# A gated cross-attention and ternary feed-forward block on 8 cores: the mask as a VectorE addition, and new orders on every engine

### Which function is being tuned?

```python
# x (32,100,512); ctx (32,361,512); mask (32,361) bool, True = may be attended; w1, w3 (1365,512); w2 (512,1365)
def attention(hidden, memory, mask):
    scores = jnp.einsum('bsd,bmd->bsm', hidden, memory) / sqrt(512)
    scores = jnp.where(mask[:, None, :], scores, -1e30)
    out = jnp.einsum('bsm,bmd->bsd', softmax(scores), memory)
    return jnp.where(jnp.any(mask, axis=-1)[:, None, None], out, 0)

def ternary_quant(w):
    s = jnp.mean(jnp.abs(w))
    return jnp.clip(jnp.round(w / s), -1.0, 1.0) * s

def ffn(x, w1, w3, w2):
    w1q, w3q, w2q = map(ternary_quant, (w1, w3, w2))
    g = silu(jnp.einsum('bsd,hd->bsh', x, w1q)) * jnp.einsum('bsd,hd->bsh', x, w3q)
    return jnp.einsum('bsh,dh->bsd', g, w2q)

x = x + tanh(g_xattn) * attention(layernorm(x), ctx, mask)
x = x + tanh(g_ffn) * ffn(layernorm(x), w1, w3, w2)
```

### Which lines change?

The mask was turned into a row of 0 and -1e30 on one partition, and a one-row product wrote it to the PSUM bank before the products of the scores added to it. Now the mask is loaded to 100 partitions, GpSimd makes the same values for all of them in 32 bits, and VectorE adds them to the scores while it takes the maximum; the sums go to `prob` in SBUF, where exp reads and overwrites them. The PSUM bank of the scores is free after the maximum and not after exp. The mask's load moves from ScalarE's queue to SyncE's. The norm 2 of entry 1 is computed on GpSimd. All sums of w1 are on ScalarE. In the feed-forward stage the four products with x2hi now go ahead of the four with x2lo, and each kind waits for its own semaphore. The last of the three context tiles is loaded with its used rows alone (rounded up to 16) for entries 1 to 3. All lists of steps and the order of the loads are new; the number of early fill products goes from 32 to 28. The diff, cut to its core:

```diff
--- before.py
+++ after.py
@@ -28,54 +28,55 @@
 
 
 LOAD_STEPS = [
-    ("x", 0), ("cn", 0, 0), ("cn", 0, 1), ("cn", 0, 2), ("x", 1), ("cT", 1), ("x", 2), ("cn", 1), ("cn", 2), ("x", 3),
-    ("cT", 3), ("cn", 3), ("w1", 0), ("w1", 1), ("w1", 2), ("w1", 3), ("w1", 4), ("w3", 0), ("w3", 1), ("w3", 2),
-    ("w3", 3),
+    ("x", 0), ("cn", 0, 0), ("cn", 0, 1), ("cn", 0, 2), ("x", 1), ("mask", 0), ("cT", 1), ("x", 2), ("x", 3), ("cn", 2),
+    ("w1", 4), ("cT", 3), ("w1", 3), ("cn", 1), ("w1", 1), ("w1", 0), ("cn", 3), ("w1", 2), ("w3", 0), ("w3", 3),
+    ("w3", 2), ("w3", 1),
 ]
 PE_STEPS = [
-    ("fill", 10, 1), ("mask", 0), ("gates", 0), ("mask", 1), ("x1T", 0), ("cTT", 0), ("cTT", 1), ("fill", 4, 1),
-    ("cTT", 2), ("scores", 0, 0, 2, 0, 256), ("scores", 0, 2, 4, 0, 256), ("fill", 6, 1), ("x1T", 1),
-    ("scores", 0, 0, 4, 256, 361), ("scores", 1, 0, 3), ("scores", 1, 3, 4), ("PT", 0), ("mask", 2), ("x1T", 2),
-    ("readout", 0, 0, 2), ("readout", 0, 2, 3), ("cTT", 3), ("PT", 1), ("cTT", 4), ("mask", 3), ("cTT", 5),
-    ("readout", 1, 0, 3), ("x1T", 3), ("scores", 2, 0, 4), ("scores", 3, 0, 1), ("x2T", 0), ("scores", 3, 1, 4),
-    ("PT", 2), ("resT", 0), ("x2T", 1), ("readout", 2, 0, 3), ("PT", 3), ("resT", 1), ("readout", 3, 0, 3), ("total", 0),
-    ("x2T", 2), ("resT", 2), ("up1_early", 0), ("up1_early", 1), ("x2T", 3), ("resT", 3), ("up1_early", 2),
+    ("fill", 7, 1), ("fill", 4, 1), ("gates", 0), ("cTT", 0), ("x1T", 0), ("fill", 5, 1), ("cTT", 1),
+    ("scores", 0, 0, 4, 0, 128), ("cTT", 2), ("scores", 0, 0, 4, 128, 256), ("x1T", 1), ("scores", 0, 0, 4, 256, 361),
+    ("scores", 1, 0, 3), ("PT", 0), ("scores", 1, 3, 4), ("x1T", 2), ("readout", 0, 0, 2), ("cTT", 3), ("cTT", 4),
+    ("cTT", 5), ("x1T", 3), ("readout", 0, 2, 3), ("PT", 1), ("scores", 2, 0, 4), ("resT", 0), ("readout", 1, 0, 3),
+    ("scores", 3, 0, 1), ("PT", 2), ("scores", 3, 1, 4), ("readout", 2, 0, 3), ("PT", 3), ("x2T", 0), ("resT", 1),
+    ("readout", 3, 0, 3), ("x2T", 1), ("total", 0), ("x2T", 2), ("resT", 2), ("resT", 3), ("up1_early", 0), ("x2T", 3),
+    ("up1_early", 1), ("up1_early", 2),
 ]
 DVE_STEPS = [
-    ("stats1", 0), ("stats1", 1), ("max", 0), ("stats1", 2), ("alpha", 0), ("max", 1), ("res", 0), ("stats1", 3),
-    ("stats2", 0), ("alpha", 1), ("norm2", 0), ("res", 1), ("max", 2), ("stats2", 1), ("alpha", 2), ("x2lo", 0),
-    ("norm2", 1), ("max", 3), ("sum", 0), ("x2lo", 1), ("sum", 2), ("res", 2), ("stats2", 2), ("alpha", 3), ("sum", 7),
-    ("norm2", 2), ("mean", 0), ("res", 3), ("x2lo", 2), ("clip", 0), ("stats2", 3), ("clip", 1), ("clip", 2),
-    ("norm2", 3), ("sum", 8), ("x2lo", 3), ("half", 0), ("clip", 3),
+    ("stats1", 0), ("stats1", 1), ("max", 0), ("stats1", 2), ("max", 1), ("stats1", 3), ("alpha", 0), ("res", 0),
+    ("stats2", 0), ("max", 2), ("alpha", 1), ("norm2", 0), ("res", 1), ("alpha", 2), ("stats2", 1), ("max", 3),
+    ("res", 2), ("stats2", 2), ("x2lo", 0), ("alpha", 3), ("norm2", 2), ("res", 3), ("mean", 0), ("x2lo", 1),
+    ("stats2", 3), ("clip", 0), ("x2lo", 2), ("norm2", 3), ("clip", 1), ("clip", 2), ("x2lo", 3), ("half", 0), ("sum", 8),
+    ("clip", 3),
 ]
 ACT_STEPS = [
-    ("tanh", 0), ("cTT", 0), ("x1T", 0), ("cTT", 1), ("cTT", 2), ("x1T", 1), ("exp", 0), ("PT", 0), ("x1T", 2),
-    ("exp", 1), ("PT", 1), ("cTT", 3), ("cTT", 4), ("cTT", 5), ("x1T", 3), ("exp", 2), ("x2T", 0), ("PT", 2), ("resT", 0),
-    ("x2T", 1), ("exp", 3), ("sum", 1), ("sum", 5), ("PT", 3), ("sum", 6), ("sum", 4), ("sum", 3), ("resT", 1),
-    ("x2T", 2), ("round", 0), ("round", 1), ("round", 2), ("resT", 2), ("x2T", 3), ("round", 3), ("resT", 3),
+    ("cTT", 0), ("x1T", 0), ("cTT", 1), ("cTT", 2), ("x1T", 1), ("exp", 0), ("PT", 0), ("tanh", 0), ("exp", 1),
+    ("x1T", 2), ("cTT", 3), ("cTT", 4), ("cTT", 5), ("sum", 7), ("PT", 1), ("exp", 2), ("x1T", 3), ("sum", 3), ("sum", 6),
+    ("resT", 0), ("PT", 2), ("sum", 4), ("exp", 3), ("sum", 0), ("PT", 3), ("sum", 1), ("x2T", 0), ("sum", 2), ("sum", 5),
+    ("x2T", 1), ("resT", 1), ("x2T", 2), ("round", 0), ("round", 1), ("resT", 2), ("round", 2), ("round", 3), ("x2T", 3),
+    ("resT", 3),
 ]
 POOL_STEPS = [
-    ("bias", 0), ("bias", 1), ("rs1", 0), ("rs1", 1), ("gate", 0), ("bias", 2), ("bias", 3), ("rs1", 2), ("rs2", 0),
-    ("rs1", 3), ("gate", 1), ("gate", 2), ("rs2", 1), ("gate", 3), ("rs2", 2), ("rs2", 3),
+    ("rs1", 0), ("bias", 0), ("bias", 1), ("rs1", 1), ("gate", 0), ("rs1", 2), ("bias", 2), ("gate", 1), ("rs2", 0),
+    ("bias", 3), ("gate", 2), ("rs1", 3), ("gate", 3), ("rs2", 1), ("norm2", 1), ("rs2", 2), ("rs2", 3),
 ]
 
-W1_SUMS = ((0, 2, "dve"), (2, 4, "act"), (4, 5, "dve"), (5, 7, "act"), (7, 8, "act"), (8, 9, "act"), (9, 10, "act"), (10, 11, "dve"))
+W1_SUMS = ((0, 2, "act"), (2, 4, "act"), (4, 5, "act"), (5, 7, "act"), (7, 8, "act"), (8, 9, "act"), (9, 10, "act"), (10, 11, "act"))
...
-    mask_in = sb("mask_in", [1, BC * M], U8)
+    mask_in = sb("mask_in", [S, BC * M], U8)
     gates_row = sb("gates_row", [1, 2])
     ones_f32 = sb("ones_f32", [1, P])
-    bias = sb("bias", [1, BC * M], BF16)
-    ones_row = sb("ones_row", [1, S], BF16)
+    bias = sb("bias", [S, BC * M])
     xh = [sb(f"xh{k}", [S, D]) for k in range(BC)]
...
-        for banks, read in ((score_bank, prob_ready), (readout_bank, x1_ready)):
+        for banks, read in ((score_bank, smax_ready), (readout_bank, x1_ready)):
...
-                    first, end = (part[0] * D, (part[0] + 1) * D) if part else (0, MC * D)
-                    sp.dma_start(ctx_n_region[:, k * MC * D + first:k * MC * D + end], ctx_n[k][:, first:end])\
-                        .then_inc(cn_loaded[k][part[0] if part else 0], 16)
+                    spans = [(part[0], part[0] + 1)] if part else [(0, MC - 1), (MC - 1, MC)]
+                    for a, b in spans:
+                        own, cols = slice(0, P if b < MC else TAIL), slice(k * MC * D + a * D, k * MC * D + b * D)
+                        sp.dma_start(ctx_n_region[own, cols], ctx_n[k][own, a * D:b * D])\
+                            .then_inc(cn_loaded[k][part[0] if part else 0], 16)
+                elif name == "mask":
+                    sp.dma_start(mask_in[:, :], mask[0:1, :].partition_broadcast(S)).then_inc(mask_loaded, 16)
                 elif name == "w1":
...
         def _(act):
-            act.dma_start(mask_in[:, :], mask).then_inc(mask_loaded, 16)
             act.dma_start(gates_row[:, :], gates_in).then_inc(gates_loaded, 16)
 
...
-                    act.activation(prob[k % 2][:, 0:M], score_bank[k % 2][0:S, 0:M], ACT.Exp, bias=nmax[k][:, :], scale=rs1[k][:, :],
+                    act.activation(prob[k % 2][:, 0:M], prob[k % 2][:, 0:M], ACT.Exp, bias=nmax[k][:, :], scale=rs1[k][:, :],
                                    accum_out=rsum[k][:, :]).then_inc(prob_ready, 1)
...
+                    dve.wait_ge(bias_ready, k + 1)
                     dve.wait_ge(scores_ready, k + 1)
-                    dve.tensor_reduce(smax[k][:, :], score_bank[k % 2][0:S, 0:M], AX.X, ALU.max).then_inc(smax_ready, 1)
+                    dve.tensor_tensor_reduce(prob[k % 2][:, 0:M], score_bank[k % 2][0:S, 0:M], bias[:, k * M:(k + 1) * M],
+                                             1.0, NEG, ALU.add, ALU.max, smax[k][:, :]).then_inc(smax_ready, 1)
                     dve.wait_ge(smax_ready, k + 1)
                     dve.wait_ge(nrs1_ready, k + 1)
                     dve.tensor_scalar(nmax[k][:, :], smax[k][:, :], FLOOR, nrs1[k][:, :], ALU.max, ALU.mult)\
...
                 i = k % 2
                 if first == 0:
                     pe.wait_ge(xT1_ready, k + 1)
+                    if k >= 2:
+                        pe.wait_ge(smax_ready, k - 1)
                     if k in ON_CHIP:
                         pe.wait_ge(cTT_ready, ON_CHIP.index(k) * MC + -(-right // P))
                     else:
                         pe.wait_ge(cT_loaded[k], 16)
                 for c in range(first, end):
                     last = pe.matmul(score_bank[i][0:S, left:right], xT1[i][:, c, :], cT[k][:, c, left:right],
-                                     start=False, stop=c == DC - 1 and right == M)
+                                     start=c == 0, stop=c == DC - 1)
                 if end == DC and right == M:
                     last.then_inc(scores_ready, 1)
 
...
-            def masked(k):
-
-                if k == 0:
-                    pe.wait_ge(ones_ready, 1)
-                if k >= 2:
-                    pe.wait_ge(prob_ready, k - 1)
-                pe.wait_ge(bias_ready, k + 1)
-                pe.matmul(score_bank[k % 2][0:S, 0:M], ones_row[0:1, 0:S], bias[0:1, k * M:(k + 1) * M], start=True, stop=False)
 
             def step(name, k, *span):
                 i = k % 2
...
                 elif name == "x2T":
-                    transposes(name, k, [xh[k][:, c * P:(c + 1) * P] for c in range(DC)], xh2_ready, k + 1)
+                    transposes(name, k, [xh[k][:, c * P:(c + 1) * P] for c in range(DC)], *xh2_made(k))
...
```

(49 more changed lines are left out.)

### What did one profiled run look like?

How to read it: one execution, slowest core, us unless ns; L and a number is a source line. 1 busy time by engine, 2 the same in 40 slices (tenths; PEclk the granted TensorE clock), 3 DMA queues, 4 the chain that set the end, 5 groups by cost and what they waited for, 6 DMA issues and landing times.

```text
span 88.5 us, 1437 instructions; the slowest of 8 cores (86.6 to 88.5 us)
## 1 busy us (share of the span) xinstructions
PE 83.5 (94%) x502; PEld 53.1 (60%) x502; DVE 53.6 (61%) x120; ACT 49.7 (56%) x88; POOL 20.3 (23%) x43
## 2 busy tenths in 40 slices
PE   5999999999999999949999999999999999999980
PEld 4668887637456644435875566655655666665570
DVE  0230605907646997798878929999699935502350
ACT  3201704254321599876699999997769599300000
POOL 6330022600241210203000000000589644700000
PEclk9999999999999999999999999999999999999999
DMA  1889999999999999999981000000000000001322
GB/s 22 242 206 292 290 346 327 288 375 356 327 314 317 328 315 337 290 340 355 337 295 56 0 0 0 0 0 0 7 0 0 0 0 0 0 7 48 135 94 93
DMA packets 4266, 14.92 MB, mean 169 GB/s; under 512 B 483, under 2 KB 1380, under 8 KB 3620
## 3 DMA queue, kind: packets, MB, share of 16 engines
q1 hardware_dynamic: 4256, 14.84, 51.8%
q10 hardware_dynamic: 4, 0.00, 0.0%
HBM read 14.02 MB, written 0.82 MB: 168 GB/s over the span
## 4 chain that ended last, share of the span: by engine, by line
PE 94%; DVE 2%; issue 1%; POOL 0%; POOLq 0%
PE Ub L717 30%; PE Ub L740 13%; PE Ub L591 7%; PE Rb L632 6%; PE Ub L604 6%; PE Ub L632 6%; PE Ub L646 6%; PE Sb L646 6%; PE Rb L717 5%; PE Sb L740 4%; PE Ub L687 4%; DVE x L540 1%; PE Sb L664 1%; PE Ub L664 1%; DVE x2lo L552 1%
## 5 line engine op out<-in xcount | busy, mean ns | idle before, releaser
L717 PE MATMUL Ub<-x2hi,wq 128*128 128x400 f16 (+3 forms) x88 | 25.5, 310 | 1.3 <-DVE x2lo L552 1.2
L717 PE MATMUL Ub<-x2lo,wq 128*128 128x400 f16 (+3 forms) x88 | 25.5, 310 | 0.0
L379 POOL TENSOR_TENSOR w_region<-gf,w_region 128x400 f16<-128x400 f32 (+1 forms) x11 | 10.4, 970 | 25.1 <-ACT w_region L459 25.1
L717 PEld LDWEIGHTS Ub<-x2hi,wq 128*128 128x128 f16 (+1 forms) x88 | 8.8, 101 | 6.3 <-DVE x2lo L552 1.5
L740 PE MATMUL Ub<-w_region,w_raw 128*128 128x400 f16 (+5 forms) x88 | 12.2, 291 | 0.0
L717 PEld LDWEIGHTS Ub<-x2lo,wq 128*128 128x128 f16 (+1 forms) x88 | 8.7, 100 | 4.5
L740 PEld LDWEIGHTS Ub<-w_region,w_raw 128*128 128x128 f16 (+1 forms) x88 | 8.2, 98 | 4.4
L591 PE MATMUL Ub<-shares 128*128 128x256 f16 x32 | 6.7, 391 | 1.0 <-POOL shares L334 1.0
L469 DVE BATCH_NORM_STATS2 bn<-x_in 100x6 f32<-100x512 f32 x4 | 2.8, 689 | 7.8 <-DMA x_in<-x 7.8
L459 ACT ACTIVATE w_region<-gf 128x400 f16<-128x400 f32 (+1 forms) x11 | 5.5, 529 | 2.9 <-DVE gf L577 2.9
L514 DVE TENSOR_SCALAR wq<-q_ring 128x1536 f16<-128x1536 int16 (+3 forms) x10 | 4.8, 480 | 3.5 <-ACT q_ring L407 3.2
(11 more groups left out here) (89 smaller groups left out, 134.8 us busy)
## 6 DMA issues: line engine op xcount, KB each, us to landing
ctx_n_region<-ctx_n SPq DMA_DIRECT2D x3, 768.0 KB, 12.3
w_raw<-w SPq DMA_DIRECT2D x2, 1024.0 KB, 24.3
ctx_t_region<-w SPq DMA_DIRECT2D x2, 1024.0 KB, 14.2
ctx_t_region<-ctx_t SPq DMA_DIRECT2D x2, 722.0 KB, 11.1
w_region<-w SPq DMA_DIRECT2D x1, 1280.0 KB, 18.6
x_in<-x SPq DMA_DIRECT2D x4, 224.0 KB, 7.8
ctx_n_region<-ctx_n SPq DMA_DIRECT2D x3, 256.0 KB, 5.7
w_region<-w SPq DMA_DIRECT2D x1, 768.0 KB, 21.3
```

The lines of the kernel that those rows point to most:

```text
L379: pool.tensor_tensor(glo[own, c, :], gf[c % HRING][own, :], ghi[own, c, :], ALU.subtract).then_inc(glo_ready, 1)
L717: last = pe.matmul(Ub[pos % NU][0:cols, first:end], wq[n][:, at:at + cols], part[:, d, first:end], start=d == 0 and part is x2hi, stop=d = ...
```

### How fast was the old version?

| | |
|---|---|
| time, median of 3 runs | 90.62 us (90.6 to 90.66) |
| time of the profiled execution | 90.57 us |
| span of its slowest core (the other cores) | 88.5 us (86.6 to 87.4) |
| TensorE (PE) busy | 83.5 us, 94% of the span |
| VectorE (DVE) busy | 53.6 us, 61% |
| ScalarE (ACT) busy | 49.7 us, 56% |
| GpSimd (POOL) busy | 20.3 us, 23% |
| HBM read, written | 14.02 MB, 0.82 MB |
| chain that ended last | PE 94%, DVE 2%, issue 1% |

### What was expected?

The prediction took TensorE, busy for 94% of the span, to bound the kernel. Savings of 0.7 us (later mask products), 0.5 us (early pair) and 0.4 us (fills) sum to 1.6 us, giving 89.0 us, range 87.7 to 90.5 us.

### Faster or slower?

The edit cost 2.5% of the run time.

The change made the kernel slower: 93.59 us (median of 4 runs, 92.49 to 94.21) against 90.64 us before (90.6 to 90.7). The ratio is 1.025, with a 95% interval of 1.017 to 1.032; it rests on the two faster runs, 92.49 and 93.27 us, because the chip has a slower state and a run over 1.5% above the fastest of its kernel, as 93.92 and 94.21 us are, may have fallen in it. The forecast was 89.0 us.

The account below looks back on a forecast made before the run.

Parts of the forecast that it names:

- the one that took the loads as unchanged: Loads at the start: no term for the moved mask load; gains were to hold as long as other engines keep up.
- the early pair of mask products: Two one-row products on TensorE where the first loads are awaited: at most about 0.52 us each, half counted, 0.5 us saved.
- The sum for the products and fills that left: TensorE's list: four one-row mask products and shorter fills at the start, 0.7 + 0.5 + 0.4 = 1.6 us saved.
- the two later mask products: One-row products of entries 2 and 3 on TensorE: at most 0.35 us each, 0.7 us saved together.
- the fills behind the first batch: Six fills at 12.24 us, at most 0.82 us: five stay and move forward; with shorter fills at the start, 0.4 us saved.
- The addition on VectorE: Mask addition over 361 elements replaces the 534 ns maximum; VectorE's path grows at most 0.2 us per entry, under TensorE work.
- The end of attention: Last readout to last x2 transposes: the 1.23 us x2lo idle time moves to those transposes, about as long; nothing counted.
- The named way to the slow side: ScalarE or VectorE delivers first rounded weights or last x2 late, wait about 2 us longer, 91.2 us; slower overall had 0.13.

### Why was the prediction wrong?

The kernel became slower because its new mask load reads one and the same HBM row of 1,444 bytes 100 times, ahead of a load that TensorE soon needs. That load alone, added to the kernel before, raised it from 90.65 to 94.11 us; the same load from 100 separate rows left it at 90.62 us. And the changed kernel with only the source of its mask replaced by 100 separate rows took 88.76 us, 0.988 of the kernel before. The two ways of measuring agree: from 1.025 to 0.988 of 90.64 us is about 3.3 us, and the load alone cost 3.5 us.

- **The step that failed is the one that took the loads as unchanged.** The prediction counted half of the early pair of mask products because they stand "where the first loads are awaited", and gave the mask's own load no term at all. By bytes that looked fair: 144 KB are half a microsecond at 290 GB/s. What it did instead: on three of eight cores the DMA engines moved only 140 to 154 GB/s from 8 to 10 us and on two others 202 and 212, where the kernel before moved 274 to 294 on every core. On the slowest core the context of entry 1 landed 12.2 us after its issue in place of 8.4, and TensorE waited 4.28 us for it.
- **The slack in front of the context of entry 1 was not looked at.** Before, it landed at 11.1 to 12.0 us, and seven of the eight cores used it at 11.95 to 12.91 us; the eighth, the slowest, used it at 14.00 us. So those seven had 0.1 to 1.6 us of slack. The changed kernel is ready for it at 11.6 to 13.1 us and gets it at 11.9 to 15.7 us; even the kernel with 100 separate rows waits up to 1.8 us.
- **A wait costs more than itself.** After 4.28 us of idle time the granted clock read 0.58 from 16 to 20 us, and six products took 3.73 us in place of 2.04. On the other two cores whose mean clock reads 0.981 the same six took 3.27 and 3.35 us. So 1.2 to 1.7 us come on top of the wait.
- **The sum for the products and fills that left was about right, its terms were not.** The prediction took 1.6 us off for four mask products and some fills. With the mask load left out, the changed kernel took 0.981 of the kernel before (0.972 to 0.990), and the forecast 89.0 / 90.62 is 0.982; with the mask from 100 separate rows it was 0.988. On core 5, which the load hardly disturbed, the starts of the products give the terms: the two later mask products 0.56 us (0.7 was counted), the early pair 0.28 us (0.5), and the fills behind the first batch 1.38 us before and 0.55 after, so 0.83 us (0.4). That makes 1.67 us against 1.6, as the errors cancel, which is luck. The last readout there started at 31.14 us against 33.32 before, 2.2 us earlier, of which about 0.35 us is one set of transposes that moved behind it, and the span went from 87.1 to 85.0 us.
- **The addition on VectorE fitted.** It took 534 to 536 ns plus 82 ns to read the maximum, against 534 ns before, inside the 0.2 us that was allowed.
- **The end of attention won nothing, as forecast, but in another way.** From the last readout to the first product of the last 100 tokens core 5 took 9.07 us before (33.32 to 42.39) and 9.16 after (31.14 to 40.30). The wait for x2lo of 1.23 us became one of 0.68 us before the first early product, whose releaser the profile does not show, and one of 0.45 us before the transposes ahead of it. So it did not move to the last transposes of x2, as the prediction had put it. The idle time is 0.1 us shorter, and the set of transposes that moved into this stretch takes that back.
- **The named way to the slow side did not happen.** The prediction feared that ScalarE and VectorE would deliver the rounded weights or x2 about 2 us later than before: on core 5 no wait of TensorE after the scores is above 0.7 us.

Why reads of one row are slow is open. On the slowest core the 100 packets have a median of 60 ns and take 11.0 us together, 1.1 us on each of ten engines, but they are spread over 5.7 us: there the time lies between them. On core 7 they take 29.0 us together, so there a part lies in the packets. Whether it matters that the eight cores do this at once, or where in HBM the row lies, was not tried. Loading the one row to 112 partitions, which spreads it on 16 engines instead of 10, did not remove the dent. Loading the mask at a later place in the queue was not tried either.

### What carries over to other kernels?

Give a load a term of its own for where it stands in its queue, and ask which load behind it is needed next and with how much slack; its bytes alone do not price it. Where a small row has to reach many partitions early, lay it out in HBM once per partition, as the run here did, or load it where nothing urgent is queued behind, which no run here tried. When the cores of one execution come apart, compare the slowest with the fastest of the same execution: the same program shows there what the wait is and what it costs.

### What did the runs show of the hardware?

- A load of one 1,444-byte HBM row to 100 partitions, 144 KB, held its queue back for up to 6 us on three or four of the eight cores, not always the same ones. From 8 to 10 us those cores moved 138 to 171 GB/s, with the DMA share at 0.55 to 0.87; from 100 separate rows of the same content all cores moved 245 to 313 GB/s, with the share at 0.89 to 1.01. On 112 partitions the one-row load fell as low as 66 GB/s (share 0.52).
- TensorE's clock fell from the higher level (2.4 GHz) to the lower (1.2 GHz) after waits for the late context of 2.4 to 4.3 us in the changed kernel and of 2.3 to 2.6 us in the kernel before with the one-row load, and those cores have a mean clock of 0.98. In the profiled execution with 112 partitions waits of 2.3 and 2.8 us left it at 0.998 and 0.999. So the length of a wait alone does not tell what it costs.
